# Moving TensorE's loop end behind the query-key products of the layer below, and adding six unread 512-column products per batch

**Trace summary.** The page is one execution under the profiler, slowest core; times in us unless marked ns, Lnnn a source line. Parts: engine busy times, 40 slices in busy tenths (PEclk is TensorE's granted clock), DMA queues, the critical chain, the costliest instruction groups (busy, mean ns, idle before and its releaser), DMA issues. The chain is left out here.

```text
span 2155.1 us, 66447 instructions
## 1 busy us (share of the span) xinstructions
PE 1944.5 (90%) x22263; PEld 1462.3 (68%) x22296; DVE 1581.8 (73%) x3230; ACT 1204.0 (56%) x3018; POOL 1579.1 (73%) x1776
## 2 busy tenths in 40 slices
PE   0799999999999999997259999999999999999997
PEld 0576667777667776675247777777777777777775
DVE  5678898888888888885236676777766677766664
ACT  3466666666666666665135555555554555545553
POOL 6336778777777777876667777777777777777775
PEclk9999999999999999999579999999999999999999
DMA  3111111111101111001048887777778878887876
GB/s 108 36 36 37 40 34 35 33 36 39 39 29 34 34 39 39 30 30 43 16 107 175 187 193 158 177 180 171 168 178 186 170 177 182 170 190 156 185 152 103
DMA packets 141452, 222.72 MB, mean 103 GB/s; under 512 B 32944, under 2 KB 65840, under 8 KB 141360
## 3 DMA queue, kind: packets, MB, share of 16 engines
q0 software_dynamic: 74752, 144.02, 33.2%
q1 hardware_dynamic: 62000, 69.24, 10.3%
q10 hardware_dynamic: 4608, 8.39, 1.0%
HBM read 136.34 MB, written 96.73 MB: 108 GB/s over the span
## 5 line engine op out<-in xcount | busy, mean ns | idle before, releaser
L2162 POOL DMA_INDIRECT out_dram<-y,m_add x300 | 498.9, 1663 | 167.9 <-POOLq L2170 110.7
L2288 PE MATMUL ps<-xh,wh 128*128 128x256 f16 x1752 | 398.3, 273 | 4.7 <-PEq L2300 4.6
L2289 PE MATMUL ps<-xh,wl 128*128 128x256 f16 x1752 | 398.3, 273 | 0.0
L2154 POOL DMA_INDIRECT xg<-z_scratch,slot_t x292 | 297.6, 1019 | 96.4 <-issue 88.6
L630 POOL DMA_INDIRECT slot_scratch<-pair,slots x256 | 306.0, 1195 | 70.3 <-issue 58.2
L2365 ACT ACTIVATE y<-ps,wts_now 128x512 f32<-128x512 f32 x294 | 185.4, 682 | 146.3 <-ACTq L2364 146.3
L2293 PE MATMUL ps<-xl,wh 128*128 128x256 f16 x1752 | 239.0, 273 | 1.1 <-PEq L2304 1.1
L2439 DVE SCALAR_TENSOR_TENSOR hx<-ps,s 64x256 f16<-64x256 f32 x146 | 62.2, 426 | 218.2 <-DVEq L2462 217.5
L2381 ACT ACTIVATE xh<-ps 128x512 f16<-128x512 f32 x146 | 87.2, 597 | 221.4 <-ACTq L2380 221.4
L2288 PEld LDWEIGHTS ps<-xh,wh 128*128 128x128 f16 x1752 | 171.4, 98 | 46.3 <-issue 13.4
L2289 PEld LDWEIGHTS ps<-xh,wl 128*128 128x128 f16 x1752 | 171.4, 98 | 33.3 <-issue 0.3
(11 more groups left out here) (345 smaller groups left out, 4999.9 us busy)
## 6 DMA issues: line engine op xcount, KB each, us to landing
wst<-in_L_ffn_w_gate_dram SPq DMA_DIRECT2D x32, 384.0 KB
wst<-in_L_ffn_w_up_dram SPq DMA_DIRECT2D x32, 384.0 KB
xt<-in_x_dram SPq DMA_DIRECT2D x32, 256.0 KB
ct<-in_ctx_dram SPq DMA_DIRECT2D x32, 256.0 KB, 2.6
out_dram<-x SPq DMA_DIRECT2D x32, 256.0 KB, 2.1
z_scratch<-zn ACTq DMA_DIRECT2D x32, 256.0 KB, 2.0
wdst<-in_L_ffn_w_down_dram SPq DMA_DIRECT2D x32, 256.0 KB
out_dram<-y,m_add POOLq DMA_INDIRECT x300, 5.0
```

What stands on the lines that cost most here:

```text
L2154: pool.indirect_dma_start(out=xg[b][:, h, :], out_offset=None, in_=z_d[:, :], in_offset=bass.IndirectOffsetOnAxis(ap=rows(h), axis=0)).the ...
L2162: pool.indirect_dma_start(out=acc_d[:, :], out_offset=bass.IndirectOffsetOnAxis(ap=m_add[:, k, h:h + 1], axis=0), in_=y[:, k, h, :], in_of ...
L2288: pe.matmul(ps[:, dst, 0:GROUP], wh[:, j, k, c0:c0 + P], xh[:, k, :], start=(k == 0), stop=False)
L2289: pe.matmul(ps[:, dst, 0:GROUP], wl[:, j, k, c0:c0 + P], xh[:, k, :], start=False, stop=False)
```

**Starting point.**

| what | value |
|---|---|
| median of 3 runs | 2156.21 us (2153.99 to 2158.24) |
| profiled execution | 2156.87 us, span 2155.1 us |
| mean granted clock of TensorE | 0.975 |
| busy: PE, DVE, POOL, ACT | 1944.5, 1581.8, 1579.1, 1204.0 us |
| PE busy in 20 of the first 21 slices of 53.9 us | 0.7 to 0.9 and more |

**Computes.**

```python
x = x + wkv(w, u, layernorm(x), ctx)                    # decayed running average over the rows
x = x + causal_attention(layernorm(x), Wa, Wp, ...) @ Wp # 16 heads of 32
# mLSTM with 16 heads: query = layernorm(x), key = value = ctx
log_D = where(lower_triangle, forget_sums, -inf) + input_gate
D  = exp(log_D - max(log_D))
C  = (query @ key.T / sqrt(32)) * D                      # "qk" times "exp(log D)"
h  = (C / max(|sum C|, exp(-max log_D))) @ value         # then a norm per head
x = x + h
# mixture of experts: top 8 of 32, a capacity for each expert
pos = place of each (token, choice) among those of its expert
x = x + scatter_add(weight * expert(x[token]))
```

**Modification.**

`qk` and the wait in front of it move from the head of step `j` to the tail of step `j-1`; their order against all other TensorE work stays the same, only the end of the loop body now lies behind them. Three products of 512 columns into bank 4 are put between `centre` and the wait for `choose`, ahead of `places`, and three more behind `weighted_v`, ahead of the waits for `log_d`. Nothing reads what they write, and the other engines' programs are unchanged.

```diff
                 def step(j, on, at=None):
-                    if on(2):
-                        pe.wait_ge(divide_by_row_sums_ready_for_pe, 1)
-                        pe.sem_inc(divide_by_row_sums_ready_for_pe, -1)
-                    if on(3):
-                        qk().then_inc(qk_ps, 1)
                     if on(4):
                         pe.wait_ge(third_norm_ready, 1)
...
                         gates().then_inc(gates_ps, 1)
                         centre().then_inc(centre_ps, 1)
+                    if on(1):
+                        keep_busy(4, 3)
                     if on(4):
                         pe.wait_ge(choose_ready, 1)
...
                         weighted_v().then_inc(weighted_v_ps, 1)
+                        keep_busy(4, 3)
                     if on(2):
                         pe.wait_ge(lt_part_ready, 1)
...
                     if on(2):
                         log_d().then_inc(log_d_ps, 1)
+                    if on(1):
+                        pe.wait_ge(divide_by_row_sums_ready_for_pe, 1)
+                        pe.sem_inc(divide_by_row_sums_ready_for_pe, -1)
+                    if on(2):
+                        qk().then_inc(qk_ps, 1)
```

More of the change, by code:

```diff
@@ L1239, in masks @@
                                       start=True, stop=False, skip_group_check=True)
[L1241 to L1246, removed]
                 def z_turn():
@@ L1376, in log_d, with qk @@
                     return m
-                def step(j, on, at=None):
-                    if on(2):
-                        pe.wait_ge(divide_by_row_sums_ready_for_pe, 1)
-                        pe.sem_inc(divide_by_row_sums_ready_for_pe, -1)
-                    if on(3):
-                        qk().then_inc(qk_ps, 1)
+                def qk():
+                    for c in range(4):
+                        for r in range(4):
+                            m = pe.matmul(ps[:, QK_BANK + r, c * T:(c + 1) * T], kT2[32 * r:32 * r + 32, c, :],
+                                          qT[32 * r:32 * r + 32, c, :], start=True, stop=True)
+                    return m
+                def step(j, on, at=None):
                     if on(4):
```

**Estimate beforehand.** The prediction took TensorE, at full clock, to bound the first part, with the experts' part untouched. About 0.4 us in each of 31 steps made 12 us, so 2168 us, 8 times in 10 between 2156 and 2180.

**After the run.** New time over old: 1.004, so close to no change.

The changed kernel takes 2165.74 us (median of 8 runs, 2163.39 to 2166.33) against 2156.76 us for the kernel before (8 runs, 2153.9 to 2159.48): a ratio of 1.004, 95% interval 1.0029 to 1.0051. That is 9 us slower. The profiled execution has a span of 2161.5 us, 6.4 us more than before, with the same mean granted clock of 0.975.

The account below looks back on a forecast made before the run.

Parts of the forecast that it names:

- TensorE bounds this part: First part of the kernel: TensorE busy 28.38 of 30 us at full granted clock 1.00, with little idle time to fill.
- Six products add 1.3 us of TensorE time: Each step of the first part: six 512-column products of 0.21 us add 1.3 us; net growth 0.3 to 0.5 us.
- The first three are paid in full at the transposition of the maxima: Products ahead of the places: 0.64 us paid there, 0.29 to 0.4 won back ahead of `v`, leaving +0.25 us.
- The three ahead of log D push log D and `qk` by 0.4 to 0.7 us: Behind the weighted values: some 0.2 us of slack, then log D and `qk` 0.4 to 0.7 later; some 0.3 taken back.
- The moved loop end may show by 0.1 us: End of TensorE's loop body: now under the shorter wait for exp(log D), not the division's; may show by 0.1 us.
- The sum: Whole first part: about 0.4 us times 31 steps is 12 us, giving 2168 us.
- The other side: Loop in the first part: loop end and products hidden, 31 steps of 0.2 us less, 2150 us; faster by over 0.2%: 0.12.

**Why the prediction was right, and where its sum was wrong.**

**The main cause.** Two things in TensorE's first part make the kernel slower. First, the six unread products: without the moved loop end they cost 0.13% (interval 0.04 to 0.22%), 0.05 us in each step of the loop. Second, and by the times the larger part, the moved loop end together with the full number of added instructions: the first work behind the loop's end is then late, by 0.08 us more in each step. The whole change measured +0.40% (0.29 to 0.51%) and, in a second set of runs, +0.38% (0.24 to 0.51%), while the products alone measured +0.13% and the move alone -0.06% (-0.15 to +0.04%). The traces place only 3.3 of the 9 us in the 25 compared steps of the loop, 1.3 of them by the products and 2.0 by the delay; where the rest arises stays open (see the sum below).

In a step of the whole change the delay is seen in the transposition of zn, the first work behind the loop's end: its four weight loads take 0.48 us in the mean, and 0.54 us or so in about every second step, where they take 0.42 us in every step with the products alone. The pause between them and the first weight load of `project` is 0.13 us or more in all steps but one:

```profile
320.07 0.42 PEld L1209 LDWEIGHTS ps<-ident,zn 128*128 128x128 f32 x4 [0.32 <-issue]
...
320.64 0.10 PEld L1246 LDWEIGHTS ps<-wph,oh 128*128 128x128 f16 x1 [0.15 <-issue]
...
349.82 0.54 PEld L1209 LDWEIGHTS ps<-ident,zn 128*128 128x128 f32 x4 [0.32 <-issue]
...
350.52 0.10 PEld L1246 LDWEIGHTS ps<-wph,oh 128*128 128x128 f16 x1 [0.16 <-issue]
```

These are two steps of the kernel after, one with the short and one with the long weight loads. With the loop's end in its old place and the same products and offsets, one of the steps with the shortest pause reads:

```profile
321.00 0.42 PEld L1209 LDWEIGHTS ps<-ident,zn 128*128 128x128 f32 x4 [0.32 <-issue]
...
321.49 0.10 PEld L1253 LDWEIGHTS ps<-wph,oh 128*128 128x128 f16 x1
```

In the mean of the steps the pause there is 0.14 us, nearly the 0.15 us of the whole change, so most of the difference is in the longer weight loads. But it is another pause: with the products alone it is, in 17 of 25 steps, the wait for VectorE's low part of o (`project`'s first load comes 0.42 us behind the end of that write, as in 24 of 25 steps of the kernel before); in the whole change that wait ends last in only 5 of 25 steps, and `project` comes 0.56 us behind that write in the mean.

The delay belongs to the loop's end: in the step of the changed kernel that is written out behind the loop, it is gone although the code is the same:

```profile
978.12 0.42 PEld L1209 LDWEIGHTS ps<-ident,zn 128*128 128x128 f32 x4 [0.32 <-issue]
...
978.61 0.10 PEld L1246 LDWEIGHTS ps<-wph,oh 128*128 128x128 f16 x1
```

It belongs to the number or the place of the instructions in the body, not to their time: with the move and only the three products ahead of log D the kernel was as fast as before (ratio 0.9999), and with three products of 32 columns added to that ahead of the places, which start the places 0.08 us later and nothing from the maxima to the transposition of zn by more than 0.02, it was 0.21% slower (0.12 to 0.30%) and the 0.54 us were back. Whether the number itself counts, or where the body then begins and ends in memory, was not separated.

Why the old place hides it was only argued: the work ahead of the loop's end was then log D, whose weight loads are issued within 0.31 us while its matmuls run for 1.14 us, which may leave TensorE's sequencer time for the branch. Now it is `qk`, whose 32 weight loads take 1.13 us beside matmuls of 1.07 us, and there is no such lead. That alone does not make the delay, though: with the move and only the three products ahead of log D the loads of `qk` take 1.13 us too, and no delay follows.

The Trainium skill, page "Runtime: NRT & Kernel Launch", section "Instruction fetch mechanics", says that a taken branch whose target is not in the fetched window forces a fetch by DMA before execution goes on. The trace shows no such fetch for this delay. These are the DMA queues of the kernel after (queue, kind, packets, MB, share of 16 engines), first over the whole span and then from 240 to 960 us, which lies within the loop:

```profile
q0 software_dynamic: 74752, 144.02, 33.0%
q1 hardware_dynamic: 62000, 69.24, 10.3%
q10 hardware_dynamic: 4608, 8.39, 1.0%
q8 instruction: 39, 0.64, 0.1%
q14 instruction: 54, 0.44, 0.1%
```

```profile
q1 hardware_dynamic: 10224, 18.62, 8.0%
q10 hardware_dynamic: 3456, 6.29, 2.3%
q0 software_dynamic: 6176, 0.21, 0.7%
```

Instructions were fetched by DMA ahead of 240 us and behind 960 us, and in none of the about 24 steps between, while the delay is there in nearly all of them. What makes the work behind the loop's end late stays open.

**TensorE bounds this part, at full clock, and there is no clock to win.** Right. The granted clock of the window from 650 to 680 us is 1.00 before and after.

**Six products add 1.3 us of TensorE time, and 0.3 to 0.5 us of it stays in each step.** The price of one was right: 0.21 us from start to start. The Trainium skill, page "TensorE: Matmul & The Clock Gate", section "Back-to-back issue gap", gives 216 ns as the isolated gap for 512 columns at the full clock, and the trace agrees (0.215 us in the products of `v`, each with its own weight load). The remainder was mis-sized: the whole step grew by 0.13 us, from 29.77 to 29.90, and the products' share of that is 0.05.

**The first three are paid in full at the transposition of the maxima, and 0.25 us is left at `v`.** The mechanism was right: places 0.63 us later, maxima 0.53 us (0.10 less than in full), and the wait for the taken places gives most of it back. But 0.14 us was left at `v`, not 0.25, and the prediction stopped too early: the wait for the WKV ratio, ahead of the turned y, takes back another 0.07. The three products alone lengthened the step by 0.03 us and the time by 0.02% (-0.07 to +0.12%).

**The three ahead of log D push log D and `qk` by 0.4 to 0.7 us, and 0.3 is taken back behind `qk`.** Log D was 0.59 us later, `qk` only 0.27, because in the kernel before it waited about 0.3 us for the division by the row sums; the transposition of zn was 0.15 later. What failed is the end of this chain: the prediction took exp(log D), ahead of that transposition, for the last wait. Behind it, `project` waits for the low part of o, computed by VectorE, whose time does not hang on log D. With these three products alone `project` was 0.02 us later and the time was the same (ratio 0.9995).

**The moved loop end may show by 0.1 us.** Near in size for the whole change: 0.08 us per step, the distance between 29.82 us (products alone) and 29.90 us. The reason given, that the wait for exp(log D) covers less than the wait for the division, was not it: moved alone, or with either group of products, the loop's end cost no measurable time, and the work behind it came as soon as with the end in its old place but for 0.03 us (moved alone).

**The sum.** Predicted were 12 us, as 0.4 us in each of 31 steps; the measured growth of a step was a third of that, 0.13 us. Up to the first scatter of the experts' part the traces differ by 5.1 us: 3.3 in the 25 traced steps of the loop, 1.1 ahead of them and 0.7 behind. In the repeated run it was 5.8 us. The spans differ by 6.4 and 8.0 us, because the experts' part, whose code is the same, was 1.3 and 2.2 us longer than in the one trace of before. Over the kernels with parts of the change that part varied between 1052.0 and 1060.1 us, so this rest is not put down to anything. So the direction was forecast for a reason that held (the kernel is slower because TensorE is given more work where there is no clock to win), but that the predicted 2168 us came near the measured 2165.74 us is in good part luck: 31 steps at the measured 0.13 us would be 4 us, and the other 5 of the 9 us have no term in the prediction. It also took the products, by the times the smaller part, for nearly all of the cost.

**The other side: products and loop end vanish in waits, 2150 us.** Nothing was saved: no variant had a ratio whose interval lies below 1. Each group of three products by itself did vanish, though (ratios 1.0002 and 0.9995).

**What to carry to other kernels.**

- A push of half a microsecond in one engine's order should be followed to the wait that ends last several operations on: here the waits for the row maxima, the taken places, the WKV ratio, the division, exp(log D) and the low part of o took back 1.2 of 1.3 us. A prediction that stops before the last of them is too dear by a multiple.
- Time a moved loop end together with the body that it will have: here six more instructions brought out a cost that the move alone did not show. With the full body the loop's end was free behind log D (8 long matmuls) and cost 0.08 us a step behind `qk` (32 short ones); that the length of the work decides it was not shown.
- Filler products had nothing to win here, as the clock in the loop was already full; three of them cost nothing measurable and six cost 0.13%.

**What the runs showed of the hardware that was not expected.**

- TensorE's work behind a loop's end can be late depending on the instructions in the body: with the end moved and up to six added instructions (three matmuls and three weight loads) the loads of the transposition of zn take 0.42 us in all steps of the loop, and the first of `project` can follow within 0.07 us (with the three ahead of log D); with twelve, the loads take up to 0.56 us, and the first of `project` comes 0.13 us or more behind them in all steps but at most one of each trace. With the same twelve and the loop's end in its old place nothing of it is seen.
- In none of these steps does a DMA packet of instructions move (from 240 to 960 us of the kernel after), so the delay comes without a fetch by DMA.
- The long and the short steps of the changed kernel alternate over much of the loop (some 29.75 and 29.90 us), although every step executes the same code. What has a period of two steps is open.
